# Two perceiver layers: the weight folding joined with the first keys, queries and maxima, and five changes in the second half

### What does this kernel compute?

```python
# L0 cross attention: x (32, 64, 256), ctx (32, 1601, 64), 16 heads of 128
q_hk = (layernorm(x) @ Wq.T).reshape(b, s, H, K)
q_big = einsum('bshk,hkq->bshq', q_hk, w_kc_q)
kv_rope = kv_c * cos + rotate_half(kv_c) * sin
q_r = einsum('bshq,hqr->bhsr', q_big, W_qr)
k_r = einsum('bld,hdr->bhlr', kv_rope, W_kr)
attn = softmax(einsum('bhsr,bhlr->bhsl', q_r, k_r))
ctx_c = einsum('bhsl,bld->bhsd', attn, kv_rope)
out = einsum('bhsd,hkd->bshk', ctx_c, w_kc_kv).reshape(b, s, H * K) @ Wo.T
# then, each on a layernorm of x and added to x:
# L0 attention (blocks of 64 tokens), L0 feed-forward (gelu, 4 of 16 blocks of 64 kept by a router),
# L1 cross attention (causal, on the first 64 rows of ctx), L1 attention, L1 experts (top 2 of 8)
x = x + L0_xattn(...); x = x + L0_attn(...); x = x + L0_ffn(...)
x = x + L1_xattn(...); x = x + L1_attn(...); x = x + L1_ffn(...)
```

### What does the change do?

In the beginning, `fold` and its block are gone. Its products run inside the block of `part_one`; its weights lie in buffers that the loop uses only later (the ring of exponentials, the sums, `kv`, `mixed`, and weights of part two), and its results go through the loop's own banks. TensorE's order is new: the query weights are folded by halves of the heads; the first half is followed by the queries and maxima of those heads, and the products of the second half, the transposes of x and the products of `to_out` stand between the steps of the maxima. VectorE does the layer norms between the rope products. The loads are put in a new order; `load_own` (weights for later) is issued after the first shift row.

In the second half: (1) the feed-forward sums lie in banks 2, 5, 6, 7 in place of 2, 3, 4, 7, and the wait for all gelu results ahead of them is gone; (2) keys and values of the context are made by matmuls on alternating halves of the rows, with inputs doubled over 128 partitions; (3) `wide_k` is zeroed by two DMAs in place of GpSimd; (4) two tiny activations call Gelu and Exp ahead of their stages; (5) the transposes of the cross attention's result wait tile by tile.

The core of the diff, beginning:

```diff
 
-        def load_ahead(sp):
-
-            sp.dma_start(turns[:, :, :, :], a["turns"]).then_inc(consts_in, 16)
-            sp.dma_start(ident16[:, :], a["ident16"]).then_inc(consts_in, 16)
-            for j in range(2):
-                sp.dma_start(k_one[j][DC:DC + 1, :], a["key_ones"]).then_inc(consts_in, 16)
-                sp.dma_start(raw[j][TAIL:P, FULL_T, :], a["raw_rest"]).then_inc(consts_in, 16)
-            for b in range(2):
-                load(sp, b, b)
-
-        fold(nc, a, x_res, ident, to_query, to_out, y_cols, load_ahead, first)
...
-        kv = [sb(f"kv{j}", [P, KT, DC]) for j in range(2)]
+        kv_both = sb("kv_both", [P, 2, KT, DC])
+        kv = [kv_both[:, j, :, :] for j in range(2)]
         k_split = sb("k_split", [P, KT, 2, DC], F16)
         k_both = [sb(f"k_both{j}", [P, L], F16) for j in range(2)]
...
-        probs = [sb(f"probs{r}", [P, 2, 512]) for r in range(RING)]
-        sums = [sb(f"sums{j}", [P, 2, 512]) for j in range(2)]
+        shared = sb("shared", [P, SHARED])
+        probs = [shared[:, 1024 * r:1024 * r + 1024].rearrange("p (e q) -> p e q", e=2) for r in range(RING)]
+        sums = [shared[:, 1024 * r:1024 * r + 1024].rearrange("p (e q) -> p e q", e=2) for r in (RING, RING + 1)]
+        held = shared[:, 1024 * (RING + 2):SHARED]
         ones = sb("ones", [P, DC])
-        held = sb("held", [P, 512])
         mixed = sb("mixed", [P, HH, 2, S])
+
+        HG = H // 2
+        wq = shared[:, 0:H * D].rearrange("p (h d) -> p h d", h=H)
+        wkc = shared[0:96, H * D:2 * H * D].rearrange("p (c h d) -> p c h d", c=2, h=H)
+        wqr = [rows_of[0:DC, first_of:first_of + HG * 192].rearrange("p (h d) -> p h d", h=HG)
+               for rows_of, first_of in ((shared, 2 * H * D), (kv_both[:, :, :, :].rearrange("p j t d -> p (j t d)"), 0))]
+        wkr = first.att_w[:, :, :, :].rearrange("p a b q -> p (a b q)")[0:DC, :].rearrange("p (h d) -> p h d", h=H)
+        wkv = mixed[:, :, :, :].rearrange("p h j s -> p (h j) s")
+        wo = own["wo1"]
+        qr_kr = [[piece[0:96, :, :].rearrange("p k (a d) -> p (k a) d", d=DC) for piece in pair]
+                 for pair in (first.att_vo, (own["wv0"], own["wo0"]))]
+        kc_kr = first.y_t[:, :, :].rearrange("p c (a d) -> p (c a) d", d=DC)
+        y_rest = sb("y_rest", [P, 2, GT, D])
+        y = [first.y[:, :, :], y_rest[:, 0, :, :], y_rest[:, 1, :, :], first.y[:, :, :]]
...
+        halves_of = [m_bank[k][:, 512 * e:512 * e + 512] for k in range(2) for e in range(2)]
+        job_bank = halves_of + halves_of[0:2] + halves_of[2:4] + [v_bank[:, :], s_bank[0][:, :]] + [v_bank[:, :]] * 4
+        dests = [qr_kr[c][g] for c in range(2) for g in range(2)]
+        dests += [kc_kr[:, HG * g:HG * g + HG, :] for g in range(2)]
+        dests += [to_query[:, c, 4 * p:4 * p + 4, :, :].rearrange("p h e d -> p (h e) d") for p in range(2) for c in range(2)]
+        dests += [to_out[:, 2 * g:2 * g + 2, :] for g in range(HH // 2)]
...
-            load_own(sp, a, own, own_in)
-            load_next(2, 0)
+            def load_x(g):
+                tiles = slice(GT * g, GT * g + GT)
+                sp.dma_start(x_res[:, tiles, :], a["x"].rearrange("(t p) d -> p t d", p=P)[:, tiles, :]).then_inc(x_in[g], 16)
+
+            def place_first_queries(piece):
+
+                heads = slice(4 * piece, 4 * piece + 4)
+                sp.wait_ge(query_high, piece + 1)
+                sp.dma_start(q_max[0][:, heads, :], q_hi[:, 0, heads, :]).then_inc(q_first_placed, 16)
+
+            for g in range(2):
+                sp.dma_start(wqr[g], a["wqr"][:, HG * g:HG * g + HG, :]).then_inc(key_weights_in, 16)
+                if g == 0:
+                    sp.dma_start(wkr, a["wkr"]).then_inc(key_weights_in, 16)
+            sp.dma_start(ident[:, :], a["ident"]).then_inc(ident_in, 16)
+            load_x(0)
+            sp.dma_start(wkc, a["wkc"]).then_inc(wkc_in, 16)
+            load_x(1)
+            sp.dma_start(turns[:, :, :, :], a["turns"]).then_inc(consts_in, 16)
+            sp.dma_start(ident16[:, :], a["ident16"]).then_inc(consts_in, 16)
+            for j in range(2):
+                sp.dma_start(k_one[j][DC:DC + 1, :], a["key_ones"]).then_inc(consts_in, 16)
+                sp.dma_start(raw[j][TAIL:P, FULL_T, :], a["raw_rest"]).then_inc(consts_in, 16)
+            load(sp, 0, 0)
+            sp.dma_start(wq, a["wq"]).then_inc(wq_in, 16)
+            load_x(2)
+            load(sp, 1, 1)
+            load_x(3)
+            sp.dma_start(wkv, a["wkv"]).then_inc(out_weights_in, 16)
+            sp.dma_start(wo[:, :, :], a["wo"]).then_inc(out_weights_in, 16)
             sp.wait_ge(rope_done, 1)
+            sp.wait_ge(job_ready, 4)
             place_kv(0, 0)
-            place_maximum_queries(0, 0)
-            place_maximum_queries(1, 1)
             for piece in range(2):
                 place_key_highs(0, 0, piece)
+            for piece in range(2):
+                place_first_queries(piece)
+            place_maximum_queries(1, 1)
             place_queries(0, 0)
+            load_next(2, 0)
             load_next(3, 1)
             place_shift(0, 0)
+            sp.wait_ge(job_ready, len(dests))
+            load_own(sp, a, own, own_in)
             walk(sp, step)
             for dst, source in ((first.att_w[:, :, :, :], "att0_w"), (first.att_b[:, :], "att0_b"), (first.block_mask[:, :], "block_mask")):
                 sp.dma_start(dst, a[source]).then_inc(first.att0_in, 16)
...
+            def job(n):
+                act.wait_ge(job_ready, n + 1)
+                src = job_bank[n][0:dests[n].shape[0], :]
+                act.activation(dests[n], src.rearrange("p (h d) -> p h d", d=dests[n].shape[-1]), ACT.Copy).then_inc(job_copied, 1)
+
+            def cols(g):
+                for c in range(2):
+                    act.wait_ge(cols_ready, 2 * g + c + 1)
+                    act.activation(y_cols[:, c, GTOK * g:GTOK * g + GTOK], s_bank[c][:, :], ACT.Copy).then_inc(cols_copied, 1)
+
+            for n in range(4):
+                job(n)
+            cols(0)
+            job(4)
             key_highs(0, 0)
-            for piece in range(2):
-                turned_copy(0, 0, piece)
+            job(5)
+            turned_copy(0, 0, 0)
+            job(6)
+            turned_copy(0, 0, 1)
+            job(7)
+            query_copy(0, 0)
+            job(8)
+            job(9)
+            query_copy(0, 1)
+            for g in range(1, NG):
+                cols(g)
+                job(9 + g)
+            job(13)
             shift_copy(0)
             key_highs(1, 1)
...
+            def normalise_rows(g):
+
+                dve.wait_ge(x_in[g], 16)
+                if g == NG - 1:
+                    dve.wait_ge(cols_ready, 2)
+                layernorm_rows(dve, Steps(dve, ln_steps, LN_STEPS * g), [x_res[:, GT * g + t, :] for t in range(GT)], [y[g][:, t, :] for t in range(GT)],
+                               first.stats, first.mv, first.half_var, first.root, first.work).then_inc(rows_ready, 1)
+
             dve.memset(ones[:, :], 1.0).then_inc(ones_made, 1)
+            normalise_rows(0)
+            normalise_rows(1)
             dve.wait_ge(consts_in, 16 * CONSTS)
             rope_products(0, 0)
+            normalise_rows(2)
             rope_products(1, 1)
+            normalise_rows(3)
             for piece in range(2):
                 query_lows(0, piece)
-            for s in range(STEPS_MAX):
-                take_max(0, s)
+                for s in range(4 * piece, 4 * piece + 4):
+                    take_max(0, s)
             shift(0)
             rope_products(2, 0)
             walk(dve, step)
...
+            def turn_rows(g):
+
+                pe.wait_ge(rows_ready, g + 1)
+                for c in range(2):
+                    if g >= 1:
+                        pe.wait_ge(cols_copied, 2 * (g - 1) + c + 1)
+                    for t in range(GT):
+                        last = pe.transpose(s_bank[c][:, P * t:P * t + P], y[g][:, t, P * c:P * c + P], ident[:, :])
+                    last.then_inc(cols_ready, 1)
+
+            def key_job(c, g):
+                for h in range(HG):
+                    last = pe.matmul(job_bank[2 * c + g][0:96, DC * h:DC * h + DC], wqr[g][:, h, 96 * c:96 * c + 96], wkr[:, HG * g + h, :], start=True, stop=True)
+                last.then_inc(job_ready, 1)
+
+            def joint_job(g):
+                for h in range(HG):
+                    for c in range(2):
+                        last = pe.matmul(job_bank[4 + g][:, DC * h:DC * h + DC], wkc[:, c, HG * g + h, :], qr_kr[c][g][:, h, :], start=(c == 0), stop=(c == 1))
+                last.then_inc(job_ready, 1)
+
+            def query_job(p, c, pairs):
+                for pair in pairs:
+                    for g in range(2):
+                        h = HG * g + 4 * p + pair
```

(146 more changed lines are left out.)

139 lines of the change are left out of this document (removed).

### What did one profiled run look like?

How to read it: one execution, slowest core, us unless ns; L and a number is a source line. 1 busy time by engine, 2 the same in 40 slices (tenths; PEclk the granted TensorE clock), 3 DMA queues, 4 the chain that set the end, 5 groups by cost and what they waited for, 6 DMA issues and landing times. The chain is left out here.

```text
span 1775.0 us, 25732 instructions
## 1 busy us (share of the span) xinstructions
PE 1675.4 (94%) x8354; PEld 744.7 (42%) x8354; DVE 1104.6 (62%) x1759; ACT 739.1 (42%) x1365; POOL 1094.5 (62%) x482
## 2 busy tenths in 40 slices
PE   7579999999999999999999999989999999999998
PEld 7422323323323333233233332323655664656654
DVE  4255576666756765667567657667665577655676
ACT  1244545455455554554545455543323420323420
POOL 0168999999999999999999999990201200001200
PEclk9779999999999999999999999999999999999999
DMA  7311111121111111211121111100412100020000
GB/s 254 120 36 36 53 52 38 35 67 39 35 38 55 45 38 35 68 38 35 47 59 33 38 38 56 30 24 14 152 25 42 19 0 12 13 51 18 12 1 24
DMA packets 60668, 81.10 MB, mean 46 GB/s; under 512 B 20123, under 2 KB 47971, under 8 KB 59557
## 3 DMA queue, kind: packets, MB, share of 16 engines
q1 hardware_dynamic: 60612, 80.38, 15.7%
HBM read 39.05 MB, written 2.16 MB: 23 GB/s over the span
## 5 line engine op out<-in xcount | busy, mean ns | idle before, releaser
L344 POOL TENSOR_TENSOR sums<-sums,probs 128x1024 f32<-128x1024 f32 (+1 forms) x341 | 848.9, 2489 | 35.7 <-ACT probs L408 10.4
L458 DVE TENSOR_REDUCE maxes<-m_bank 128x1 f32<-128x801 f32 (+1 forms) x512 | 482.4, 984 | 383.4 <-PE m_bank L587 382.6
L408 ACT ACTIVATE probs<-s_bank 128x512 f32<-128x512 f32 (+1 forms) x832 | 474.4, 599 | 446.1 <-PE s_bank L608 429.7
L619 PE MATMUL v_bank<-probs,kv 128*64 128x512 f32 (+1 forms) x1664 | 409.4, 610 | 0.0
L605 PE MATMUL s_bank<-q_both,k_both 128*128 128x512 f16 (+1 forms) x832 | 324.5, 390 | 16.5 <-ACT probs L408 13.2
L608 PE MATMUL s_bank<-q_shift,k_one 65*128 65x512 f16 (+1 forms) x832 | 318.3, 383 | 1.6 <-DMA q_shift<-shift_row 1.6
L605 PEld LDWEIGHTS s_bank<-q_both,k_both 128*128 128x128 f16 (+1 forms) x832 | 81.3, 98 | 349.9 <-ACT probs L408 208.0
L1156 POOL TENSOR_TENSOR xs<-xs,xmax 128x512 f32<-128x512 f32 x32 | 33.4, 1042 | 262.0 <-DVE xmax L1375 262.0
L619 PEld LDWEIGHTS v_bank<-probs,kv 128*64 128x64 f32 (+1 forms) x1664 | 100.4, 137 | 205.8 <-issue 155.7
L587 PE MATMUL m_bank<-k_one,q_max 64*128 64x512 f16 (+2 forms) x512 | 133.8, 342 | 29.2 <-DVE maxes L458 27.6
L587 PE MATMUL m_bank<-k_both,q_max 64*128 64x512 f16 (+2 forms) x512 | 133.9, 343 | 0.0
(11 more groups left out here) (163 smaller groups left out, 1837.4 us busy)
## 6 DMA issues: line engine op xcount, KB each, us to landing
kv<-kv_next SPq DMA_DIRECT2D x32, 416.0 KB, 2.9
raw<-in_ctx SPq DMA_DIRECT2D x32, 384.0 KB
q_both<-q_hi SPq DMA_DIRECT2D x128, 64.0 KB, 2.1
wo<-in_wo SPq DMA_DIRECT2D x2, 2048.0 KB, 12.9
q_max<-q_hi SPq DMA_DIRECT2D x32, 128.0 KB, 2.4
k_one<-k_both SPq DMA_DIRECT2D x32, 128.0 KB, 2.2
q_shift<-q_lo SPq DMA_DIRECT2D x64, 64.0 KB, 2.0
k_one<-k_both SPq DMA_DIRECT2D x32, 72.1 KB, 1.9
```

Source lines behind the costliest of these rows:

```text
L344: pool.tensor_tensor(sums[j][0:rows(k), :, :], before[0:rows(k), :, :], probs[k % RING][0:rows(k), :, :], ALU.add).then_inc(sum_added, 1)
L408: act.activation(probs[k % RING][0:n_rows, half, :], s_bank[u % 2][0:n_rows, :], ACT.Exp).then_inc(exp_done, 1)
L458: dve.tensor_reduce(maxes[:, g, part:part + 1], m_bank[r][:, 0:end - first], AX.X, ALU.max).then_inc(max_taken, 1)
L619: last = pe.matmul(v_bank[DC * half:DC * half + DC, :], kv[j][0:rows(t), t, :], probs[t % RING][0:rows(t), half, :], start=(t == 0), stop= ...
```

### What were the times without the change?

| what | value |
|---|---|
| median of 3 runs | 1776.69 us (1764.01 to 1776.96) |
| profiled execution | 1776.82 us, span 1775.0 us |
| PE busy | 1675.4 us, 94% of the span |
| DVE, POOL, ACT busy | 1104.6, 1094.5, 739.1 us |
| mean granted TensorE clock | 0.979 |
| first block ends, second begins | 57 to 58 us |
| first score of the loop | 99.62 us |
| second block ends, third begins | 1247 us |

### What happened to the run time?

Run time went down by 1.4%.

The changed kernel takes 1749.22 us (median of 4 runs, 1748.0 to 1750.81) against 1774.29 us of the kernel before in the same comparison; the ratio is 0.9857, 95% interval 0.9822 to 0.9892. The profiled executions span 1748.0 and 1775.0 us, 27.0 us apart.

The account below looks back on a forecast made before the run. The loop was taken as bound by TensorE and untouched, with the change acting on its two ends. 1776.7 - 22 (beginning) - 3 (first scores) + 4 (later weights) - 6 (second half) gave about 1750 us, range 1736 to 1766.

Parts of the forecast that it names:

- -22 us to the first shift row: Before the loop: other TensorE work fills its idle times, so the shift row comes at about 77 us, 22 less.
- first scores at a fuller clock, 3 us: Right after the first shift row: the first scores run at a fuller TensorE clock and give 3 us more.
- 4 us for the later weights: Loop start: later weights issued just before the loop, with the next batch's keys queued behind them, cost some 4 us.
- the third block gives 6 us: Second half: the keys, the tile-by-tile wait and the gelu wait together give about 6 us.
- The step on the context's values: Second half: values (3.72 us, four times) could halve, but nearly all turns into a longer wait for `xp` behind them.
- The step on the keys, the tile-by-tile wait and the gelu wait, 6 us: Second half: the keys, the tile-by-tile wait (0.88 us, four times) and the gelu wait save about 6 us together.
- The strongest way to the other side: Own weights and zeros (4 MB) block copies behind them; masks wait for most of 37 us: 1785 us, held unlikely.

### Why was the prediction right in its total, and wrong in three of its terms?

The prediction was 1750 us with a range of 1736 to 1766; measured were 1749.2. Its terms were -22 us to the first shift row, -3 us for a fuller clock at the first scores, +4 us for later weights in the way of the next batch's keys, and -6 us in the third block. The profiled executions show -23.4, then +7.3 for the whole loop, and -10.9. Against the forecast the beginning gave 1.4 us more and the third block 4.9 us more, while the loop cost 7.3 us where 4 - 3 = 1 was forecast: errors of 6.3 us to either side cancelled. That the total came out so close is luck.

**Main cause: TensorE's idle time ahead of the loop.** It was 28.7 us between the first weights and the first shift row, and is 8.3 us; with 3.0 us less busy time at a higher granted clock (0.92 against 0.80) that makes the 23.4 us. The forecast had both parts of this: 59 us of work and 9 us of waits, against 59.3 and 8.3 us measured. With the same block and the same products, but all steps of the maxima behind the rest, the shift row came at 84.16 us and the kernel took 1757.0 us. So 14.6 us are won by making keys, queries and layer norms beside the weight folding, in one block, and 8.2 us by putting products between the steps of the maxima, where TensorE had idled 1.98 us at each. Five profiled executions with the same beginning had the shift row at 73.7 to 77.5 us, so these shares are good to some 2 us. With the new beginning alone the kernel took 1759.3 us.

**The step "first scores at a fuller clock, 3 us" failed.** The last two steps of the maxima have nothing between them (waits of 0.65, 1.98 and 2.27 us), and the first scores again last 0.61 to 0.63 us each, as in the kernel before; at full clock, later in the loop, they last 0.38 or 0.39. The clock gained up to 70 us did not carry over into the loop: the first ten scores were as slow as before, and nothing came of the 3 us.

**The step "4 us for the later weights" was too small.** The mechanism was right, the size not. The copy of the next batch's keys (`k_one`), issued behind eight loads of 3.2 MB, landed after 9.2 us where it had taken 2.3, and TensorE stood for 6.0 us; behind that gap it ran on at the lower clock. The loop took 1155.8 us in place of 1148.5. With the loads issued in the first pass of the loop, behind the placements of the next batch, the copy took 2.3 us, the loop 1148.9 us, and the kernel 1742.3 us, 7.0 us less than the change as it was made. Of the 7.3 us, 6.0 are the wait, and about 1.3 the lower clock behind it, which the sum left out: the next batch's first maxima take 0.58 us each behind the gap and 0.39 where there is none. The Trainium skill, page "DMA: Bandwidth & Descriptors", section "Queues, rings and completion order", says that each DMA engine consumes its descriptors in ring order and that a completion count lands only after every earlier write of that engine. The 9.2 and 2.3 us agree.

**The step "the third block gives 6 us" left out its largest term.** The first pair of attentions went from 36.5 to 32.3 us. Nothing in the sum stood for this: the two memsets of GpSimd that zeroed `wide_k` (the buffer of the context's keys) had held up tiny VectorE instructions of the layer norm (3.44 us for one that takes 0.17 alone), and the addition of bias rows behind them a tiny instruction of the softmax (1.20 in place of 0.17). VectorE came late with the scores, TensorE waited 2.38 us for the exponentials and did the next products in 3.65 us in place of 1.97. With the memsets put back, and all else as changed, the pair took 36.5 us again. The kernel then took 1751.7 us against 1749.2, a difference that its noise doesn't clear; the 4.1 us are read from the stage, which took 36.5 us in all three traces with the memsets and 32.3 in all four without.

**The step on the context's values held.** It said that halving this work would nearly all turn into longer waits. Paired on two halves of the rows the values take 2.00 in place of 3.72 us at full clock (in one of the four stages, behind a wait of 2.64 us, they took 3.79 at a lower clock). With the pairing alone taken back the kernel took 1749.1 us, the same by its noise. The first cross attention of a pair of groups took 32.49 us either way: the chain through VectorE's layer norm of the other group, the masked scores and the exponentials ends last there. The second took 33.07 us without and 31.92 with the pairing in the last two groups, and showed no gain in the first two. So 1 to 2 us of 6.9 came through.

**The step on the keys, the tile-by-tile wait and the gelu wait, 6 us, held about.** The keys take 1.13 in place of 1.98 us at full clock, four times: 3.4 us. Of each of the four transposes a wait of 0.88 us is gone, and they take 0.3 us longer: 2.3 us. Against this stands a longer wait for the copies into `wide_k` in the second cross attention of a pair: 1.3 us in all before, 4.1 after. The 16 copies are issued over 11.4 us from the moment that the keys are ready, and TensorE now comes sooner. In the last two groups, where both traces show full clock, the feed-forward stage became 1.05 us shorter and the first cross attention 1.5, while the second without the pairing took what it took before (33.07 and 33.05 us). An estimate for both pairs of groups from this is 5 us. None of these parts was run alone. The removed wait for the gelu results brought nothing that the trace shows: the wait at that place ends with VectorE's masking, 5.3 us over four times before and 5.4 after. Nor did the two tiny activations: each moves a table load of 1.28 us that lay in idle time of ScalarE before as well. The rest of the 6.7 us behind the first attentions differs between executions with the clock: the second cross attention of the first two groups took 33.7 to 35.5 us in five executions of kernels with these changes.

**The strongest way to the other side did not happen.** The zeros were feared to hold back the masks of the feed-forward stage for most of 37 us, at 113 GB/s. The DMA engines moved 351 GB/s in the first attentions, the zeros landed 17.8 us after their issue, and the first copy for the masks was issued 32 us after them.

### What carries over to other kernels?

When a stage ahead of a loop takes turns between two engines, independent work of the engine that bounds fits between the turns; but count the idle time of the whole stage, as here the larger part was won by starting the chain of the other engines earlier. Issue bulk loads behind the small copies that the next step waits for: here their order alone was worth 7 us, beside 25 us for the whole change. Of a matmul stretch made shorter right ahead of a wait for another engine little comes through (here 1 to 2 us of 6.9), and that can be read from the trace before any code is written. Look also at what an engine off the critical path does to its neighbours: two memsets whose result was wanted much later cost some 4 us.

### What did the runs show of the hardware that was not expected?

While GpSimd ran two memsets of 128x4096 elements (3.5 us each) and two additions of 128x1024 behind them (2.3 us each), five VectorE tensor_scalar instructions on 128x4 elements lasted 1.2 to 3.4 us each, against 0.16 to 0.39 us in the kernel without the memsets, and three of them ended within 0.03 us of the GpSimd instruction beside them. bn_stats and bn_aggr beside the same memset kept their usual 0.41 and 0.15 us. The Trainium skill, page "GPSIMD Engine Reference", section "1. Specifications", says that GpSimd shares its SBUF interfaces with VectorE, with contention for instructions in a 2-port mode or with two SBUF inputs. The trace agrees that there is contention, and shows its size for one-input instructions; whether the mode is what singles them out was not tried.

The clock's price is not only the gap, and it is not the same each time. In the second cross attention of the kernel with the new beginning alone, 2.3 us of waiting for a copy were followed by products of the values in 6.41 us in place of 3.72, and the stage took 41.7 us at a granted clock of 0.80, where the kernel before takes 34.3. In the kernel with the values unpaired, a wait of 2.1 us at the same place was followed by the same products in 3.72 us.
